# Attention inside a macaron block: probabilities times values in groups of three steps instead of two

## The diff under test

TensorE does values for three steps in slots 0 (the last three of the pair before), 3, 6 and 9, instead of two in every odd slot. `sums` of the first half moves from slot 7 to 9 and `take` of it from 5 to 7. On VectorE its `turn` and `invert` move from slot 9 to 11, and its `turn_back` from slot 10 to slot 0 of the next pair, behind `query_low` and the two late additions.

```diff
-                    if s % 2:
-                        if s > 1:
-                            values_when_ready(p, s - 2, first, more)
-                        elif not first:
-                            values_when_ready(p - 1, NS - 1, False, more)
-                        values_when_ready(p, s - 1, first, more)
+                    if s == 0 and not first:
+                        for t in range(NS - 3, NS):
+                            values_when_ready(p - 1, t, False, more)
+                    if s % 3 == 0 and s > 0:
+                        for t in range(s - 3, s):
+                            values_when_ready(p, t, first, more)
...
-                    if s == 7:
+                    if s == 9:
                         pe.wait_ge(add_done, added(p, KB - 1))
                         pe.wait_ge(o_taken, 2 * p + 1)
                         sums(0, sums_ps[0])
...
                 pairs(pe, slot)
-                values_when_ready(NP - 1, NS - 1, False, False)
+                for t in range(NS - 3, NS):
+                    values_when_ready(NP - 1, t, False, False)
...
-                    if s == 5:
+                    if s == 7:
                         take(p, 0)
...
-                    if s == 9:
+                    if s == 11:
                         turn(2 * p, sums_ps[0])
...
-                    if s == 9:
+                    if s == 11:
                         invert(2 * p)
...
-                    if s == 10:
-                        turn_back(2 * p)
+                    if s == 0 and not first:
+                        turn_back(2 * p - 2)
...
                 pairs(ve, slot)
+                turn_back(2 * NP - 2)
                 add(NP - 1, NS - 2)
```

## The computation

```python
x = x + 0.5 * ffn(layernorm(x))            # 2 shared and 16 routed experts
x = x + attn(layernorm(x))
x = x + 0.5 * ffn(layernorm(x))

def attn(x):                               # 1024 tokens, 16 heads, causal
    ...
    scores = jnp.clip(jnp.einsum('bhqd,bhkd->bhqk', q, k), -80.0, 80.0)
    scores = jnp.where(causal, scores, -jnp.inf)
    weights = softmax(scores / sqrt(192))
    attn = jnp.einsum('bhqk,bhkd->bhqd', weights, v)
    return attn.reshape(B, S, H * 128) @ W_O.T
```

## Baseline

| what | before |
| --- | --- |
| time, median of 3 runs | 530.54 us |
| the profiled execution's own time | 529.51 us |
| its span | 527.8 us |
| TensorE busy, whole span | 503.0 us (95%) |
| VectorE busy, whole span | 461.0 us (87%) |
| stretch 163.0 to 190.0 us: TensorE, VectorE busy | 27.00, 26.67 of 27.00 us |
| stretch 190.0 to 218.4 us: TensorE, VectorE busy | 28.32, 25.92 of 28.40 us |
| stretch 275.0 to 303.4 us (one pair): TensorE, VectorE, ScalarE busy | 28.27, 27.91, 15.87 of 28.40 us |
| granted TensorE clock in these three stretches | 1.00 |

### Profiler output for the unedited kernel

How to read it: one execution, slowest core, us unless ns; L and a number is a source line. 1 busy time by engine, 2 the same in 40 slices (tenths; PEclk the granted TensorE clock), 3 DMA queues, 4 the chain that set the end, 5 groups by cost and what they waited for, 6 DMA issues and landing times.

```text
span 527.8 us, 8983 instructions
## 1 busy us (share of the span) xinstructions
PE 503.0 (95%) x2876; PEld 387.4 (73%) x2876; DVE 461.0 (87%) x973; ACT 242.7 (46%) x384; POOL 92.5 (18%) x86
## 2 busy tenths in 40 slices
PE   6899999999889999999999999999899899999995
PEld 5778899898567565666665656656488799989985
DVE  6799898888879989999999999998855569889986
ACT  2334444444666465656464555644201444444441
POOL 4474443420020000000000000000000034335310
PEclk9979999999899999999999999999999899999999
DMA  7922112000000000000000000000220001111002
GB/s 241 421 86 61 34 47 60 0 1 1 0 2 0 2 2 1 1 0 0 0 0 0 0 0 0 0 2 0 81 60 21 2 5 56 60 40 40 0 2 80
DMA packets 9098, 18.57 MB, mean 35 GB/s; under 512 B 1136, under 2 KB 3184, under 8 KB 8944
## 3 DMA queue, kind: packets, MB, share of 16 engines
q1 hardware_dynamic: 8928, 18.22, 10.6%
q10 hardware_dynamic: 144, 0.02, 0.0%
HBM read 17.19 MB, written 1.05 MB: 35 GB/s over the span
## 4 chain that ended last, share of the span: by engine, by line
PE 62%; DVE 27%; issue 7%; ACT 1%; DVEq 1%; DMA 0%; ACTq 0%
PE ps L234 15%; PE ps L235 14%; PE ps L236 14%; PE ps L644 5%; DVE psum_acc L1110 5%; PE ps L533 4%; DVE qu L1069 3%; DVE q_lo L1075 3%; PE ps L379 2%; DVE x L955 2%; DVE pr L1089 2%; PE ps L421 2%; PE ps L514 2%; PE ps L541 2%; DVE pr L1085 1%
## 5 line engine op out<-in xcount | busy, mean ns | idle before, releaser
L955 DVE SCALAR_TENSOR_TENSOR x<-ps,g_now,x 128x256 f32<-128x256 f32 x256 | 106.1, 477 | 17.0 <-PE ps L236 16.9
L768 ACT ACTIVATE pr<-ps 128x1024 f32<-128x1024 f32 (+1 forms) x96 | 77.3, 813 | 94.7 <-PE ps L236 94.1
L318 POOL TENSOR_TENSOR w_hi<-w_raw,ones 128x512 fp32r<-128x512 f32 x32 | 33.6, 1051 | 352.1 <-PE ps L236 347.4
L234 PE MATMUL ps<-w_hi,m_hi 128*128 128x256 f32 x288 | 82.8, 287 | 3.1 <-DVE m_lo L961 3.1
L235 PE MATMUL ps<-w_lo,m_hi 128*128 128x256 f32 x288 | 82.2, 285 | 0.0
L236 PE MATMUL ps<-w_hi,m_lo 128*128 128x256 f32 x288 | 82.1, 285 | 0.0
L533 PE MATMUL ps<-pr,vv 128*64 128x512 f32 (+3 forms) x384 | 73.0, 500 | 1.0 <-DVE pr L1085 0.7
L698 ACT CAST m_hi<-mm 128x512 fp32r<-128x512 f32 x72 | 44.7, 621 | 59.6 <-PE ps L236 59.3
L234 PE MATMUL ps<-q_hi,kk_hi 128*128 128x512 f32 (+1 forms) x192 | 70.5, 367 | 1.3 <-DVE q_lo L1075 0.5
L692 ACT ACTIVATE mm<-ps 128x512 f32<-128x512 f32 x72 | 43.1, 599 | 54.5 <-PE ps L236 51.1
L236 PE MATMUL ps<-q_hi,kk_lo 128*128 128x512 f32 (+1 forms) x192 | 66.2, 345 | 0.0
(11 more groups left out here) (116 smaller groups left out, 774.6 us busy)
## 6 DMA issues: line engine op xcount, KB each, us to landing
w_raw<-in_ffn SPq DMA_DIRECT2D x36, 256.0 KB, 2.7
wo<-in_wo SPq DMA_DIRECT2D x1, 2048.0 KB, 13.7
x<-in_x SPq DMA_DIRECT2D x8, 128.0 KB, 2.6
out<-x SPq DMA_DIRECT2D x8, 128.0 KB, 1.8
uq<-in_uq SPq DMA_DIRECT2D x1, 512.0 KB, 6.2
uk<-in_uk SPq DMA_DIRECT2D x1, 512.0 KB, 7.0
qr<-in_qr SPq DMA_DIRECT2D x1, 512.0 KB, 7.8
qs<-in_qs SPq DMA_DIRECT2D x1, 512.0 KB, 8.4
```

The costliest lines, as they stand in the source:

```text
L234: nc.tensor.matmul(o, ah, bh, start=start, stop=False, skip_group_check=True)
L318: nc.gpsimd.tensor_tensor(w_hi[:, slot, :], w_raw[:, slot, :], ones[:, 0:1].to_broadcast([P, EW]), ALU.mult).then_inc(w_cut[f], 1)
L768: nc.scalar.activation(pr[:, s % NPB, :, 0:w], ps[s % 2][:, :, 0:w], ACT.Exp, scale=SCALE).then_inc(exp_done, 1)
L955: nc.vector.scalar_tensor_tensor(out=x[:, t, :], in0=unit_out(m, b), scalar=0.5 if j is None else g_now[:, t, j:j + 1], in1=x[:, t, :], op ...
```

## Timing with the edit

Run time went up by 0.67%.

The changed kernel took 533.52 us (median of 20 runs, 530.51 to 536.97) against 530.03 us of the kernel before (20 runs): a ratio of 1.0067, 95% interval 1.005 to 1.0084. It is slower by about 3.5 us. The profiled execution took 534.32 us, its span is 532.6 us.

The account below looks back on a forecast made before the run. The loop of waits between TensorE and VectorE was taken to bound each pair: +1.2 us over six pairs, less 0.9 us at the first turn and 0.5 us in the last pair, -0.2 us in all: 530.4 us, range 528.4 to 532.4.

Parts of the forecast that it names:

- The loop: Wait loop between VectorE and TensorE per pair: +0.85 us step 0 values, -0.65 us turn-back, +0.2 us; +1.2 us over six.
- fewer alternations on TensorE: Two of six alternations between scores and values go per pair: 0.6 us a pair on TensorE, little use in the loop.
- The start: First of six turns, where VectorE waits 2.2 us: TensorE is behind, so three alternations fewer bring 0.9 us.
- The end: Last pair, VectorE waits 1.0 us for exponentials: scores come earlier, later sums take about half back, -0.5 us.
- The strongest way to slower: Early wait and tail give nothing, TensorE's longer part costs 0.25 us in seven pairs: 532.3 us; slower by over 0.3%: 0.24.

## Afterwards

### Why the prediction was wrong

The forecast was no change: 530.4 us, a loss of 0.2 us in each loop, paid back by gains at the start and at the end of attention. The kernel took 533.5 us.

**What set the outcome.** TensorE used to multiply the values of step 0 (0.85 us) in slot 1, while it had to wait anyway for VectorE's low queries, the low parts that the scores of step 4 need. The grouping moved them behind those scores, into the stretch in which VectorE waits for TensorE at the turn, where it transposes the sum that TensorE has added up. With step 0 alone put back into slot 1, and the other blocks left at three steps, the kernel took 527.7 us, below the 530.4 us of the kernel before on the same chip; with step 0 alone moved late in the kernel before, it took 538.0 us, and a loop (one pair, from turn to turn) 28.48 instead of 27.63 us. So the kernel is slower because of the place of one step: put back, it takes away 5.78 of the 5.87 us by which attention is longer in the traces. The other moves nearly balance in those traces: with step 0 put back, the five loops are 1.41 us and the last one 0.33 us shorter than before, and the stretch behind them is 1.86 us longer.

**The loop: right.** The forecast held that VectorE and TensorE wait for each other once per pair, that TensorE's part grows by 0.85 us and that VectorE's part loses a turn-back (its second transposition, behind the inversion) of 0.65 us, +0.2 us. TensorE's part grew from 5.61 to 6.47 us (+0.86), and a loop from 27.63 to 27.89 us (+0.26); so VectorE's part gave 0.60. With the turn-back alone put ahead of the low queries again, undisturbed loops took 28.67 us, 0.78 more, so this term too is where it was looked for. The forecast that fewer alternations on TensorE are of little use there held as well: TensorE's busy time in five loops fell from 137.53 to 135.75 us, 0.36 us per loop (0.6 in the forecast), and the loop grew longer. Two of its figures were off without harm: a pair takes 27.63 us from turn to turn, not the 28.4 us of the stretch that was read, which enters no term; and a block's 1.86 us less an alternation of 0.3 us gives 0.78 us as its half, not 0.85 us, so that the forecast came this near to the measured 0.86 us is in part luck.

**The start: wrong, in its sign.** The step said that VectorE's long first wait at a turn (2.15 us) shows TensorE behind, so that three alternations fewer up to there bring 0.9 us. The wait is 2.23 us after, and this stretch grew from 40.90 to 41.76 us. The first pair has the same meeting of low queries and scores of step 4: TensorE stood still 0.98 us there, with nothing left to do in the wait. The three alternations fewer made TensorE 0.28 us less busy in this stretch (40.63 to 40.35 us), where the step had counted 0.9. With step 0 back in slot 1 the stretch took 40.87 us. The prediction had applied its own mechanism to the loops between the pairs, and counted the first pair by TensorE's total work.

**The end: wrong, in its sign.** The step expected 0.5 us back, since scores come earlier in the last pair. Instead the last loop grew by 1.82 us and the rest by 1.88 us. In the last pair TensorE has no products for the queries of a next pair to do, while the low queries come as late as in the loop ahead of it, 20.02 us behind the turn in both. So TensorE waited 1.49 us for them (0.73 us before, ahead of step 0's values), and behind this wait the granted clock was 0.57: matmuls of 512 columns followed each other in 0.43 us instead of 0.23. Behind the wait for the last sum (2.40 us) it was 0.62, and the sum took 1.97 instead of 1.08 us. With both waits filled with products that go nowhere, the clock stayed at 1.00, and in the traces 3.04 of the 5.87 us that attention had lost were back. The other 2.83 us are 0.94 in the first pair, 1.24 in the five loops, 0.22 in the last one and 0.43 behind it, where VectorE waits 0.64 us for the late first sum of the last pair. Putting step 0 back removed the fall in the last pair, but not the one behind the wait for the last sum; whether the late first sum or the last block of three made that wait longer (1.72 us before) was not tested.

**How this makes the 3.5 us of the median.** The first pair and the five loops alone are 0.86 + 1.31 = 2.17 us; with the end but without the falls of the clock it is 2.83 us, with both falls 5.87 us. The median lies between. With both waits filled the median is 2.3 us above the kernel before on the same chip, in line with 2.83. How often the falls happen is not settled: they are in all three traces of the changed kernel, but its 20 runs spread over 6.5 us, with a mean granted clock over the whole span of 0.989 in the fastest and 0.977 in the slowest, and unchanged stages contribute to that spread: between 130 and 155 us, ahead of attention, the granted clock was 0.93 in the trace of the kernel before and 1.00 in that of the changed one.

The strongest way to slower had the growing loop in it and named 532.3 us; it expected the end to give nothing, where it cost.

### What to carry to other kernels

Where two engines wait for each other once per loop, cost a reordering by which side of the meeting point each piece lands on: work done while the engine waits is free, and the same work behind the meeting point is paid in full: 0.85 us of matmuls moved there made each loop 0.85 us longer when nothing else was moved. Apply the mechanism to the first and the last turn of the loop too, where neighbouring work is missing and the waits are longest. A wait of TensorE that grows can be paid twice, by the wait and by the clock granted behind it; look at the granted clock behind the longest waits before counting on free time there.

### What the runs showed of the hardware that was not expected

The granted clock fell behind waits of 1.46 to 1.49 us, in an otherwise dense stream of matmuls, and not each time: with the turn-back put ahead of the low queries again, five equal loops have the same wait of 1.46 to 1.47 us ahead of the same matmul, and the clock was 0.57 behind it in the first and fifth, and 1.00 behind it in the three between, whose loops took 28.66 to 28.67 us instead of 30.25 and 30.28. In the kernel before a wait of 1.72 us ahead of the last sum left the clock at 1.00; with step 0 alone moved late, the same wait of 1.72 us was followed by a granted clock of 0.58 over 4 us. Behind a fall, matmuls of 512 columns followed each other in 0.43 us against 0.23, which is the lower of the two levels (1.2 against 2.4 GHz); one fall cost 1.6 us of a loop. The Trainium skill, page "TensorE: Matmul & The Clock Gate", Part 1, says that the default state is throttled and that activity releases the throttle. The traces agree in so far as the clock fell behind idle time and rose again among the matmuls behind it: in the last pair of the changed kernel it was 0.50 from 358.14 to 360.14 us and 1.00 from 361.14 us on. The Trainium skill, "TensorE: Matmul & The Clock Gate", Part 1, also says that the number of slow matmuls at the start of one kernel differs from run to run; here even equal loops of one execution differ.

The step from scores to values and back costs TensorE time of its own: the first score matmul behind a values block takes 0.34 us to the next one, where 0.23 us is usual, and TensorE was 0.36 us less busy per pair with two such alternations fewer. The Trainium skill, page "TensorEngine Tiling (Array Packing)", Tiling Modes, says that a change of the tiling mode drains TensorE; the values use a 128*64 tile and the scores 128*128, so the rows are in line with that. They do not show that the tile is the reason: behind the idle 0.69 us of the changed kernel, where the tile stays at 128*128, the first score matmul takes 0.33 us to the next one too.
